# A fused transformer kernel: the attention loop in steps of two key tiles, its row maximum from the sum and the difference of the two key halves

**Profile.** One profiled execution on the slowest core, in us unless ns is written; L12 is line 12 of the kernel. 1 busy time (PEld: TensorE's weight loads), 2 busy tenths in 40 slices (PEclk: granted clock), 3 DMA queues, 4 the chain that ended last, 5 costly groups with the idle time before them and its releaser, 6 DMA issues.

```text
span 2113.3 us, 37663 instructions
## 1 busy us (share of the span) xinstructions
PE 1969.1 (93%) x12000; PEld 808.2 (38%) x12000; DVE 1655.9 (78%) x2510; ACT 1017.3 (48%) x1762; POOL 1089.0 (52%) x459
## 2 busy tenths in 40 slices
PE   4899999999999987899988999999999999989999
PEld 1233333333333323566652333333333333246666
DVE  7777777777777789788887777777777777588886
ACT  5445444444554445444463454444444544454445
POOL 0567776777677763000005767776776677820000
PEclk7899999999999999999998999999999999999999
DMA  5111121111111212000011111211111112000000
GB/s 140 31 31 31 40 50 30 30 30 30 30 30 41 49 40 72 1 0 0 0 31 31 31 31 30 44 45 30 30 30 30 30 32 55 3 1 1 0 0 21
DMA packets 32248, 63.87 MB, mean 30 GB/s; under 512 B 6073, under 2 KB 17721, under 8 KB 32195
## 3 DMA queue, kind: packets, MB, share of 16 engines
q1 hardware_dynamic: 32194, 63.19, 12.8%
HBM read 11.66 MB, written 1.05 MB: 6 GB/s over the span
## 4 chain that ended last, share of the span: by engine, by line
PE 73%; DVE 15%; issue 9%; ACT 2%; DMA 0%; DVEq 0%; SPq 0%
PE ps L579 16%; PE ps L566 9%; PE ps L567 8%; DVE mxp L764 7%; PE ps L553 5%; PE ps L1013 4%; PE ps L597 3%; DVE att L787 3%; PE ps L590 3%; PE ps L995 3%; PE ps L1014 3%; PE ps L1015 3%; PE ps L997 3%; PE ps L996 3%; PE ps L1018 2%
## 5 line engine op out<-in xcount | busy, mean ns | idle before, releaser
L827 POOL TENSOR_TENSOR acc<-acc,pt 128x1024 f32<-128x1024 f32 x384 | 929.2, 2420 | 128.5 <-ACT pt L654 105.6
L654 ACT ACTIVATE pt<-ps 128x512 f32<-128x512 f32 x1024 | 558.2, 599 | 737.5 <-PE ps L567 732.3
L764 DVE TENSOR_REDUCE mxp<-ps 128x2 f32<-128x1024 f32 x512 | 611.7, 1218 | 127.0 <-PE ps L553 119.1
L579 PE MATMUL ps<-pt,vb 128*64 128x512 f32 x2048 | 555.9, 621 | 0.0
L566 PE MATMUL ps<-heads 128*128 128x512 f16 x1024 | 399.4, 390 | 8.1 <-ACT pt L654 8.1
L567 PE MATMUL ps<-heads 67*128 67x512 f16 (+1 forms) x1024 | 395.6, 386 | 0.0
L827 POOL TENSOR_TENSOR acc<-pt 128x1024 f32<-128x1024 f32 x64 | 151.9, 2373 | 370.2 <-ACT pt L654 370.2
L1074 ACT ACTIVATE pt<-ps,now_b 128x512 f32<-128x512 f32 x288 | 189.4, 690 | 217.5 <-PE ps L997 217.1
L566 PEld LDWEIGHTS ps<-heads 128*128 128x128 f16 x1024 | 100.5, 98 | 465.8 <-ACT pt L654 287.3
L787 DVE RECIPROCAL att<-ps 128x128 f32<-128x128 f32 x256 | 240.4, 943 | 12.1 <-PE ps L590 12.1
L1013 PE MATMUL ps<-w2h,heads 128*128 (+1 forms) x1152 | 213.6, 223 | 12.1 <-DVE heads L1160 11.8
(11 more groups left out here) (134 smaller groups left out, 2203.5 us busy)
## 6 DMA issues: line engine op xcount, KB each, us to landing
heads<-pair SPq DMA_DIRECT2D x64, 384.0 KB, 4.4
heads<-pair SPq DMA_DIRECT2D x64, 256.0 KB, 4.8
heads<-pair SPq DMA_DIRECT2D x64, 128.0 KB, 4.7
stage<-in_fw SPq DMA_DIRECT2D x16, 256.0 KB, 3.8
heads<-mrow SPq DMA_DIRECT2D x128, 1.0 KB
x<-in_x SPq DMA_DIRECT2D x4, 256.0 KB, 3.1
acc<-in_wa SPq DMA_DIRECT2D x2, 512.0 KB, 6.0
acc<-in_wb SPq DMA_DIRECT2D x2, 512.0 KB, 3.7
```

What stands on the lines that cost most here:

```text
L579: last = nc.tensor.matmul(ps[HD * h:HD * h + HD, 6, :], vb[b][:, kt, HD * h:HD * h + HD], pt[:, u % 4, h, :], start=(kt == 0), stop=(kt == ...
L654: nc.scalar.activation(pt[:, u % 4, h, :], ps[:, 4 + h, :], ACT.Exp, scale=self.scale).then_inc(self.probs, 1)
L764: nc.vector.tensor_reduce(mxp[:, t_, :, half], slot, AX.X, ALU.max).then_inc(self.max_ready, 1)
L827: nc.gpsimd.tensor_tensor(acc[:, c], one, pt[:, u % 4], ALU.add).then_inc(self.summed, 1)
```

**Starting point.**

- time, median of 3 runs: 2114.62 us (2112.18 to 2117.59)
- profiled execution: span 2113.3 us
- PE busy: 1969.1 us (93%)
- DVE busy: 1655.9 us (78%)
- POOL busy: 1089.0 us (52%)
- ACT busy: 1017.3 us (48%)
- L654, exponential of 128x512, ACT: 1024 times, mean 599 ns
- L676, Q or K out of PSUM, 128x1024 float32, ACT: mean 1128 ns (200 to 760 us)
- L827, running sum of probabilities, 128x1024, POOL: 384 times, mean 2420 ns
- L749, split of Q or K, both operands in SBUF, 128x1024, DVE: mean 1294 ns

**Reference program.**

```python
x = x + attn_a(layernorm(x))       # x: (2, 1024, 128), 16 heads of 64, with its own MLP inside
x = x + moe(layernorm(x))          # 8 experts, the top 2, and a shared one
x = x + attn_b(layernorm(x))       # 16 heads of 64
x = x + moe(layernorm(x))

# both attentions, per batch row and head:
scores = q @ k.T * scale           # attn_a adds -999 at (first query, last key)
p = softmax(scores, axis=-1)       # subtracts the maximum of the row
att = p @ v
out = att @ Wo + bo
```

**Patch.** The loop goes in eight steps of two key tiles. The untransposed scores against the keys of the first half (K0) and of the second half (K1) are no longer computed as such: VectorE forms K0+K1 and K0-K1 (`dve_k_sums`), and one pair of matmul groups gives the products of 128 queries with the difference and with the sum. ScalarE takes the absolute value of the difference into SBUF as fp16 (`act_abs`), and one VectorE instruction per head computes half of sum plus absolute value, which is the greater of the two scores, and its maximum over the row (`dve_max`).

PSUM is laid out anew: banks 0 to 3 hold the four score tiles of a step, and after their exponentials the difference (0 and 1) and the sum (2 and 3); in steps 3, 4 and 5 the sum goes to banks 6 and 7. Banks 6 and 7 also take Q, K, V, `T` and `Y`; bank 4 the product with the values, bank 5 the row sums. The high part of Q has two buffers. The staging of expert weights has two buffers for three, and their conversion is spread over the last three iterations of the first attention, where it stood in the last alone. The banks and waits of the stages behind the attentions follow.

```diff
+STEPS = U // 2
+        qhs = [pair[:, QH, :], sb("qh1", [P, S], F16)[:, :]]
+        ksum = sb("ksum", [P, 2, 512], F16)
+        mabs = sb("mabs", [P, 2, 2, 512], F16)
-        stage = sb("stage", [P, 3, 2 * HID], F32)
+        stage = sb("stage", [P, 2, 2 * HID], F32)
...
+            def pe_iteration(self, e, n, p, b, first=False, last=False, feed=True):
+                for s in range(STEPS):
+                    self.pe_scores(e, n, b, s, first)
...
+                    if s == 2:
...
+                        self.pe_row(e, 1, 7)
+                        if not first:
+                            self.pe_y(e, 2 * n - 2, 0, p + b - 1)
...
+                    if s == 6 and not last:
...
+                            self.pe_y(e, 2 * n - 1, 1, p + b - 1)
...
+                        self.pe_row(e, 0, 7)
...
+                    if s == 0 and not last:
+                        self.pe_qk(e, 1, p + b, 1 - b, self.RING)
+                    if s == 1 and not last:
+                        self.pe_v(e, p + b, 1 - b, self.RING)
+                    if s == 7 and feed:
+                        self.pe_qk(e, 0, p + 1, b, self.RING)
...
+                            self.pe_step_pair(e, n, b, s, first)
+                        if s > 0:
+                            self.pe_pv(e, n, b, s - 1)
...
+                    if s == 1 and not first:
+                        self.pe_sums(e, 2 * n - 1, 1)
+                    if s == 5:
+                        self.pe_sums(e, 2 * n, 0)
...
+            def pe_scores(self, e, n, b, s, first):
...
+                            e.wait_ge(self.probs, 2 * U * n + 2 * u + h - 3)
+                            if paired and j == 0 and h == 0:
+                                e.wait_ge(self.diff_abs, pairs)
+                            if paired and j == 1 and beside:
+                                e.wait_ge(self.max_done, 2 * pairs - 1 + h)
+                        o = ps[:, 2 * j + h, :]
...
+            def pe_step_pair(self, e, n, b, s, first):
+                e.wait_ge(self.probs, 2 * U * n + 4 * s + 2)
...
+                if s in self.IN_RING:
+                    self.pe_pair(e, s - 1, 1 - b, 0, self.RING)
+                else:
+                    self.pe_pair(e, s - 1, 1 - b, 0, 2, 2 * U * n + 4 * s + 4)
...
+            def pe_pair(self, e, i, b, diff_bank, sum_bank, probs=None):
+                for k, bank, full, one in ((1, diff_bank, self.diff_full, minus16), (0, sum_bank, self.sum_full, ones16)):
+                    if k == 0 and probs is not None:
+                        e.wait_ge(self.probs, probs)
+                    for h in range(2):
+                        r = slice(HD * h, HD * h + HD)
+                        last = nc.tensor.matmul(ps[:, bank + h, :], qhs[b][r, P * i:P * i + P], ksum[r, k, :],
+                                                start=True, stop=True)
...
-                    nc.vector.tensor_reduce(mxp[:, t_, :, half], slot, AX.X, ALU.max).then_inc(self.max_ready, 1)
...
+            def act_abs(self, e, m, i, bank):
...
+                nc.scalar.activation(mabs[:, i % 2], ps[:, bank:bank + 2, :], ACT.Abs).then_inc(self.diff_abs, 1)
...
+            def dve_k_sums(self, e, m):
...
+                for k, op in enumerate((ALU.add, ALU.subtract)):
+                    nc.vector.tensor_tensor(ksum[:, k, :], pair[:, KH, 0:512], pair[:, KH, 512:1024], op).then_inc(self.k_sums, 1)
...
+            def dve_max(self, e, m, i, bank):
+                e.wait_ge(self.sum_full, 8 * m + i + 1)
+                e.wait_ge(self.diff_abs, 8 * m + i + 1)
+                if not isinstance(m, int):
+                    nc.vector.memset(idle[:], 0.0)
+                for h in range(2):
+                    nc.vector.tensor_tensor_reduce(out=mabs[:, i % 2, h, :], in0=ps[:, bank + h, :], in1=mabs[:, i % 2, h, :],
+                                                   scale=0.5, scalar=-3.0e38, op0=ALU.add, op1=ALU.max,
+                                                   accum_out=mxp[:, i, h:h + 1]).then_inc(self.max_done, 1)
...
+        WEIGHT_STEP = ((13, 4), (13, 5), (14, 4), (14, 5), (15, 0), (15, 1), (15, 4), (15, 5))
```

More of the change, by code:

```diff
@@ L217, in build @@
             load_sem(name)
-        staged = [sem(f"staged{i}") for i in range(3)]
+        staged = [sem(f"staged{i}") for i in range(2)]
         w_hi = sem("w_hi")
@@ L398, in __init__ @@
                 self.att_ready = s("att_ready")
+                self.y_full = s("y_full")
                 self.y_added = s("y_added")
[L402 to L424, removed]
-            def pe(self, e):
[L428 to L439, removed]
+            def pe(self, e):
+                self.pe_prologue(e)
                 e.wait_ge(rows_ready, self.rows)
@@ L442, in pe @@
                     e.wait_ge(loads["mask"], 16 * B)
[L443 to L449, removed]
+                self.pe_iteration(e, 0, 0, 0, first=True)
@@ new lines, in pe, with pe_prologue @@
+                with e.Fori(0, 6) as j:
+                    self.pe_iteration(e, 2 * j + 1, j, 1)
+                    self.pe_iteration(e, 2 * j + 2, j + 1, 0)
+                self.pe_iteration(e, 13, 6, 1)
+                self.pe_iteration(e, 14, 7, 0, feed=False)
+                self.pe_iteration(e, 15, 7, 1, last=True, feed=False)
+                self.pe_pv(e, 15, 1, STEPS - 1)
+            def pe_prologue(self, e):
+                e.wait_ge(*self.turn.ready(1, 0))
+                e.wait_ge(self.wsplit_lo, 1)
+                self.pe_qk(e, 0, 0, 0, 0)
+                e.wait_ge(*self.turn.ready(1, min(1, self.turn.n - 1)))
+                e.wait_ge(self.wsplit_lo, 2)
+                self.pe_qk(e, 1, 0, 0, 2)
+                e.wait_ge(self.q_out, 2)
+                e.wait_ge(self.k_sums, 2)
+                for i in range(self.PAIRS_EARLY):
+                    if i > 0:
+                        e.wait_ge(self.diff_abs, i)
+                    if i == 1:
+                        e.wait_ge(self.k_out, 2)
+                    if i >= 2:
+                        e.wait_ge(self.max_done, 2 * i - 2)
+                    if i == 5:
+                        e.wait_ge(self.mrow_ready, 1)
+                    self.pe_pair(e, i, 0, 4, 2 * (i % 2))
+                    if i == 4:
+                        e.wait_ge(self.mneg_ready, 1)
+                        self.pe_row(e, 0, 2)
+                        self.turn.pe(e, 2)
+                        self.turn.pe(e, 3)
+                e.wait_ge(*self.turn.ready(1, self.turn.n - 1))
+                e.wait_ge(self.wsplit_lo, 3)
+                e.wait_ge(self.max_done, 2 * self.PAIRS_EARLY)
+                self.pe_v(e, 0, 0, 4)
@@ L451, in pe_last_sums @@
             def pe_last_sums(self, e):
-                self.pe_sums(e, NIT, 1)
+                self.pe_sums(e, 2 * NIT - 1, 1)
             def pe_last_y(self, e):
[L455 to L463, removed]
-                    c, kt = divmod(u, KT)
[L465 to L469, removed]
-                    for h in range(2):
[L471 to L485, removed]
@@ new lines, in pe_scores @@
+            def pe_scores(self, e, n, b, s, first):
+                hb = heads[b]
+                rows = HD + 3 if self.masked else HD + 1
+                if s == 0:
+                    e.wait_ge(self.assembled, 96 * (n + 1))
+                    e.wait_ge(self.max_rows[0], 32 * (n + 1))
+                if s == 4:
+                    e.wait_ge(self.max_rows[1], 32 * (n + 1))
+                if s == 0:
+                    pairs, beside = 8 * n + 7, True
+                elif s == 1:
+                    pairs, beside = 8 * n + 8, True
+                else:
+                    pairs, beside = 8 * (n + 1) + s - 1, s - 1 not in self.IN_RING
+                paired = not at(n, NIT - 1) or s < 2
+                for j in range(2):
+                    u = 2 * s + j
+                    c, kt = divmod(u, KT)
+                    keys, queries = slice(P * kt, P * kt + P), slice(512 * c, 512 * c + 512)
+                    for h in range(2):
+                        if first and s == 0:
+                            e.wait_ge(self.max_done, 2 * self.PAIRS_EARLY)
+                        else:
+                            e.wait_ge(self.probs, 2 * U * n + 2 * u + h - 3)
[4 more added lines that the diff above has]
+                        o = ps[:, 2 * j + h, :]
+                        nc.tensor.matmul(o, hb[:, h, KA, keys], hb[:, h, QA, queries], start=True, stop=False)
+                        nc.tensor.matmul(o, hb[0:rows, h, KB, keys], hb[0:rows, h, QB, queries],
+                                         start=False, stop=True).then_inc(self.scores, 1)
@@ new lines, in pe_pair @@
+            def pe_pair(self, e, i, b, diff_bank, sum_bank, probs=None):
[6 more added lines that the diff above has]
+                                                start=True, stop=True)
+                    if self.masked and i == 0:
+                        for h in range(2):
```

(232 more changed lines are left out.)

496 lines of the change are left out of this document (210 added, 286 removed).

**Outcome.** Run time went down by 5.6%.

The changed kernel takes 1997.38 us, median of four runs (1995.36 to 1997.73), where the kernel before took 2114.39 us beside it: 0.9442 of the time, with an interval of 0.9428 to 0.9455. The profiled execution took 1995.36 us, its span 1993.3 us.

A forecast was written before the change was run, and what follows sets the result against it. TensorE's order of work was taken to bound the attention loop; 2.4 and 1.44 us gained, less 1 to 1.5 us of new waits, left 2.5 us in 32 iterations, 80 us, with 5 us lost: 2040 us, range 1985 to 2120 us.

The forecast's parts named there:

- TensorE's order of work bounds the loop: Attention loop, 46.7 us an iteration: TensorE hardly waits and loses some 0.1 us at every change of matmul kind.
- fewer changes from one kind of matmul to the next: TensorE's order in the attention loop: groups twice as long, eight double steps lose 0.3 us less each, 2.4 us an iteration.
- the wait of 1.44 us for VectorE's reduce ahead of an output projection: TensorE in the attention loop: its one wait of 1.44 us for the reduce should go.
- the saving of VectorE: Attention loop: sixteen reduces of 1.22 us give way to sixteen passes and two key sums, some 5 us less, off the path.
- The sum: Whole kernel: 2.5 us saved in each of 32 iterations, 80 us, with 5 us lost elsewhere.
- new waits of the scores for the absolute value: Attention loop: next scores wait for ScalarE's absolute values; 1 to 1.5 us given back for new waits.
- The new instructions: Attention loop: a VectorE maximum pass with its reading at 0.8 us, a ScalarE absolute value at about 1.1 us.
- 5 us are lost outside the loops: Expert weights and the stages behind the loops: taken as even, with 5 us lost.
- The way to the other side: Attention loop: serial chain holds TensorE about 0.7 us a step, 5.6 us an iteration against 3.8 gained; near 2170 us; slower 0.19.

**Why the prediction was right, and where it was short.**

The forecast was 2040 us (1985 to 2120) and faster; the kernel takes 1997.4 us, 117 us less than before, where 75 us were forecast. The main cause: TensorE's order of work bounds the attention loop, and an iteration of it, of which there are 32, fell from 46.67 to 42.71 us. Fewer changes of matmul shape gave some 2.4 us of that, waits of TensorE for VectorE that went gave 1.96 us, and new waits took 0.36 us back; these three make 4.0 us, and 3.96 us were measured, so nothing is left over in the iteration for the rest of the change. The two halves needed each other, as four kernels tell:

| TensorE's order | old maximum | light maximum |
|---|---|---|
| one key tile at a time | 46.67 us | 44.71 us (reduce over half of the columns) |
| two key tiles at a time | 45.93 us | 42.71 us |

- That TensorE's order of work bounds the loop: right. The columns through it stayed the same but for some mask matmuls, and the iteration moved with the gaps between its matmuls in each of the four kernels.
- That fewer changes from one kind of matmul to the next save 2.4 us an iteration: right, mechanism and size. With the first tile's product with the values put between the difference and the sum, two more changes in a step cost 0.25 us (4.51 us for 4.26), without a wait. Counted by the matmuls' shapes in two traces (128, or 64 or fewer, rows and columns), an iteration has some 49 changes of shape in the old order and some 30 in the new; 19 times half of the 0.25 us makes 2.4 us, an estimate. At a light maximum the order is worth 44.71 - 42.71 = 2.0 us, after 0.36 us of new waits.
- That the wait of 1.44 us for VectorE's reduce ahead of an output projection goes: right, and too small. There was a second, shorter one in each iteration. With the reduces over half of their columns in the old order, all waits of this sort went and gave 1.96 us.
- That the saving of VectorE lies off the path: wrong. Its work fell from 381.2 to 349.4 us of 500 busy, 35.6 to 29.9 us an iteration, and without that the waits stay. With the old reduces in the new order the kernel took 2108.4 us, 0.9986 of the time before: no output projection waited any more, but the scores waited for the reduces instead, 1.66, 0.36 and 0.96 us in one iteration. The sum was spared this mistake, since it booked the wait ahead of the projection as gone without VectorE's part in it.
- That 1 to 1.5 us of an iteration are given back to new waits of the scores for the absolute value: this is the term that was mis-sized most. The waits measured about 0.36 us, two gaps of 0.15 and 0.21 us ahead of a step's second score tile, and they are for VectorE's pass of the maximum; the absolute value ended 0.10 us or more ahead of the scores that need its banks. By the program's order a step hides the chain: the projections, transposes and output projections stand between the scores and the pair of difference and sum where the sum has to wait for the second tile's exponentials, and in the three steps without them the sum goes to other banks. The difference between 1.0 to 1.5 us and 0.36 us makes 20 to 36 us in 32 iterations; the waits ahead of the projections, 1.96 us for 1.44, make another 17 us. Together they make 37 to 53 us and cover the 43 us by which the forecast was high. Both errors went the same way, so that the result lies in the range owes nothing to errors that cancel.
- The new instructions were priced well: 0.69 us and 0.08 us for a pass and its reading (0.8 us forecast), 1.03 us for an absolute value (1.1 us).
- That 5 us are lost outside the loops: 4.5 us were, 2.4 and 3.1 us in the two mixtures of experts against 1.0 us gained in the lead-in.
- The way to the other side, a chain of exponential, difference, absolute value, maximum and next scores that holds TensorE 0.7 us in every step, did not come true, but it is near. With the first tile's product moved ahead of the second score tile, so that the difference came 1.0 us later, TensorE waited 0.7 us for the absolute value in two of the eight steps. With the two more changes of kind that this order has in six steps, the kernel lost 92 of the 117 us (2089.4 us), about half of it to waits: 3.3 us of an iteration, of which the changes are 1.5 us.

That the change of kind is a change of the array's shape and not of the data type is read from the changed kernel's timeline. Score matmuls, of 128 and of 67 rows in turn, follow one another after 0.22 us, and after the same 0.22 us come a projection in fp16 (441.64 to 441.86) and the output projection in float32 (436.34 to 436.56), both of 128 rows; the difference and sum, whose matmuls use 64 rows, come after 0.31 us (422.70 to 423.01). The Trainium skill's page "TensorEngine Tiling (Array Packing)", section "Key Properties", says that a change of tiling mode, and not of the tile alone, drains TensorE. The trace agrees, and prices it: about 0.1 us a change.

**What to carry to other kernels.**

When a TensorE-bound loop mixes matmuls of different tile shapes, count the changes of shape in its order and group the matmuls of one shape; read the gaps from the starts, not from the busy share, which hid them at 93%. Grouping makes the bursts longer, so first look whether the engine that frees the banks keeps up: here the same order with the heavy reduce gained nothing, and relief of that engine without the order gained half of what the loop's iteration gained. When a chain through three engines is added, find work that does not depend on it and put it where the chain would show.

**What the runs showed of the hardware.**

A change between a matmul of 128 rows and 128 columns and one of 64 rows or 64 columns cost TensorE about 0.1 us (0.31 us from a score matmul to the pair, 0.25 us for two more changes in a step), while a change from fp16 to float32 at 128 rows and columns cost nothing that the starts show (0.22 us from a score matmul to a float32 projection, as between score matmuls). Two matmuls of 64 rows each, on different halves of the rows, took together about what one of 128 rows does: four of them, the difference and the sum, start 0.54 us before what follows them (423.01 to 423.55), and 0.1 us of that is the change.

VectorE's multiplication of two float32 operands in SBUF (128x512) took 691 ns where GpSimd was idle (at 765.3 and 1750.6 us) and 2540 ns as the median over the changed kernel; before, the median was 1382 ns. GpSimd's additions, also out of SBUF, are closer together now (394.8 us of 500 busy for 356.9 us); that this is why the median rose, no run shows. The Trainium skill's page "SBUF — State Buffer", section "Who interferes with whom", says that a VectorE instruction with two inputs in SBUF contends with a GpSimd instruction that reads SBUF, and that one with at most one input there, outside the 2-port modes, does not contend with GpSimd. The trace agrees: beside the additions the multiplication took 2540 ns for 691 ns, and VectorE's passes of the maximum, with one operand out of PSUM and only one out of SBUF, kept their 0.69 us.
